# Second stage of a fused convolution and mixture-of-experts kernel: scales in batches, inverse roots on VectorE, x1 written into its rows

## The chip, the cores and the metric

The kernel runs on one core of a Trainium2 chip. The metric is the device time of one execution in microseconds, the median of several runs. The core has five engines with instruction streams of their own, which wait for each other through semaphores: TensorE (PE), VectorE (DVE), ScalarE (ACT), GpSimd (POOL) and SyncE (SP, which here only issues DMA transfers).

## What is computed

The reference, cut to what matters (`x` is 1 x 256 x 64 x 128, `protein_pair` 256 x 256 x 64, `compound_pair` 64 x 64 x 64):

```python
z = layernorm(_ln_c(x), ln_w, ln_b)
ab = sigmoid(z @ gate_w + gate_b) * (z @ lin_w + lin_b) * z_mask
g = sigmoid(z @ eg_w + eg_b)
block1 = einsum('bikc,bkjc->bijc', protein_pair, ab)
block2 = einsum('bikc,bjkc->bijc', ab, compound_pair)
x = x + g * (layernorm(block1 + block2, lnc_w, lnc_b) @ as_w + as_b) * z_mask     # "x1"

t = x.reshape(16384, 128)            # a mixture of 8 experts on each token, two of them chosen
u = _ln_t(t)
logits = u @ Wr + br
top_p, top_idx = top_k(softmax(logits), 2); weights = top_p / top_p.sum()
xn = layernorm(u)
xe = xn * ln_g[e] + ln_b[e]
y[e] = gelu(xe @ W1[e] + b1[e]) @ W2[e] + b2[e]
out = t + sum over the two chosen of weights * y
```

## The kernel before

The 256 rows i are cut into two halves of 128, which lie on the 128 partitions; a half has 64 columns j, so a half is 64 tokens on each partition. The program has three stages.

**Stage 1** (to 114 us) normalises x, makes `ab` and the gates g, and stores the gates in DRAM.

**Stage 2** runs for half 0 and then for half 1. It begins with the *block* part: TensorE transposes `ab` (line 1104, copied by ScalarE in line 591), then makes the sums block1 + block2 for 32 pairs of channels (lines 1128 and 1132). For each pair ScalarE copies a piece of `protein_pair` (line 604), and after every four pairs the sums into `B` (line 598). The block code is written out straight.

Then come 16 groups of TG = 4 columns, in a software pipeline (`pipeline` emits a head, a hardware loop over four groups at a time, and a tail). For a group n:

- VectorE takes bn_stats of its four columns of `B` (line 884) and makes the variance in a chain of small instructions, each of which waits for the one before (`statistics`, lines 897 to 916).
- GpSimd raises the variance to the power -0.5 (`power`, line 454).
- VectorE makes scale and shift with the mask (`deviations`, lines 939 to 943), which counts `b_ready`.
- ScalarE applies them (`norm_b`, line 622), TensorE transposes (`bT`, line 1141), ScalarE copies (`bT_copy`, line 617), TensorE multiplies by as_w (`as_mm`, line 1150).
- VectorE multiplies by the gate and adds x (`gate_b`, lines 949 and 951): that is x1 of the group, in the ring `gr` of four buffers. Gates and x are loaded by SyncE (`load_gates`, lines 346 and 348) four groups ahead.
- VectorE takes bn_stats of x1 (line 888) in the `statistics` of four steps later, and its inverse roots go through the same power on GpSimd and are written beside the row (lines 928 and 930).
- TensorE transposes x1 (`x1T_mm`, line 1157), ScalarE copies that (line 635) and also copies x1 into the `rows` to be sent (line 637); TensorE makes the logits (line 1164), ScalarE copies them (line 640).

In a step ScalarE issues bT_copy of the group before, then norm_b of this one, then x1T_copy and logit_copy of older ones.

**Routing** (`choose(b)`, lines 796 to 872, on VectorE) takes the two best experts of each token of a batch, and its place in the lists of expert pairs. It has three batches: half 0 whole, and half 1 cut at SPLIT = 28 columns. Each step of the chain counts the semaphore `tail`; ScalarE makes the weights by sigmoid (`weights`, line 649), TensorE the counts over partitions (`ranks`, lines 1090 and 1091). In half 0 weights(0) stands behind the whole second stage of ScalarE, ahead of half 1's copies of `ab`; ranks(0) stands on TensorE between half 1's transposes and its block. GpSimd then sends each row of 128 tokens to its places in DRAM with an indirect DMA: the 64 of half 0 by `move_rows` (line 464), the first AHEAD = 7 groups of four in the block part of half 1, the others in fours between the powers of half 1; the 64 of half 1 by `scatter` (line 475). VectorE's last step of a batch, `tail_done`, releases them.

Behind it the weights of the experts are loaded (SyncE, lines 359 to 364) and split into two f16 parts (lines 1004 and 1008 on VectorE, 1185 and 1186 on TensorE), a table of tiles is made (lines 966 to 988), and pad rows are stored (lines 369 and 375).

**Stage 3**, from line 387 on SyncE, loads tiles of tokens by that table and runs the experts on them. It starts when all rows have landed (lines 381 to 385).

Of the kernel before, what the change touches and what calls it, by code (L numbers as in the profile page):

```python
# [11 lines left out]
P = 128  # L12
NP, NC, E, C = 256, 64, 128, 64
IC = NP // P
TG = 4
# [26 lines left out]
X1LAG = 4  # L42
STEPS = GH + X1LAG


SPLIT = 28
BATCHES = ((0, 0, NC), (1, 0, SPLIT), (1, SPLIT, NC))
AHEAD = 7
# [81 lines left out]
def build(nc, x, pp, cp, z_mask, ln_w, ln_b, lnc_w, lnc_b, gate_w, gate_b, lin_w, lin_b, eg_w, eg_b,  # L130
          as_w, as_b, Wr, br, ffn_g, ffn_b, W1, b1, W2, b2, out, g_dram, row_dram, row2_dram):
    with ExitStack() as ctx:
# [20 lines left out]
        work = sb("work", [P, 5632])  # L153
        zh = work[:, 0:1024].rearrange("p (s t e) -> p s t e", s=2, t=TG)
# [7 lines left out]
        stats_ = sb("stats", [P, 96])  # L162
        mv_ = sb("mv", [P, 80])
        vv_ = sb("vv", [P, 24])
        rs_ = sb("rs", [P, 24])
        shift_ = sb("shift", [P, 8])
        stats2 = stats_[:, :].rearrange("p (s t v) -> p s t v", s=2, t=2 * TG)
        mv2 = mv_[:, :].rearrange("p (s v t) -> p s v t", s=2, v=5)
        vv2, rs2 = (a[:, :].rearrange("p (s t) -> p s t", s=2) for a in (vv_, rs_))
        shift2 = shift_[:, :].rearrange("p (s t) -> p s t", s=2)  # L170
        rsm_ = sb("rsm", [P, 8])
        rsm2 = rsm_[:, :].rearrange("p (s t) -> p s t", s=2)
# [42 lines left out]
        TAIL, FSTEPS = 25, 16  # L215
# [5 lines left out]
        class Choice:  # L221
# [4 lines left out]
            def __init__(self, space, nj, eqs, oh, rank, ohp, keep, m12, base):  # L226
                def take(start, size):
# [8 lines left out]
                self.base = take(base, NG)  # L236

# [13 lines left out]
        choices = [Choice(work, NC, 2048, 2560, 2048, 2944, 4224, 3584, 4672),  # L251
                   Choice(ABf, SPLIT, 4480, 4480 + NE * SPLIT, at, at + 2 * nk, at + 3 * nk, at + 4 * nk, at + 4 * nk + 10 * SPLIT),
                   Choice(work, NC - SPLIT, 0, 512, 1024, 2816, 3712, 4608, 5376)]
        at += 4 * nk + 10 * SPLIT + NG
        choices[2].keep = ABf[:, at:at + NG * (NC - SPLIT) // 2].bitcast(bf16).rearrange("p (g j) -> p g j", g=NG)
        at += NG * (NC - SPLIT) // 2
        pad = ABf[:, at:at + RB * ROW2].rearrange("p (b r) -> p b r", b=RB)
# [20 lines left out]
            "stat_done aggr w_var var_done rs_done b_step b_ready b_norm bT_psum bT_copied as_done as_mul x1_done "  # L278
            "x1T_psum x1T_copied x1_kept logit_psum logit_done "
            "rs_kept tail w_given rank_psum keep_set tail_done "  # L280
# [24 lines left out]
        def _(sp):  # L305
# [27 lines left out]
            for h in range(IC):  # L333
# [17 lines left out]
                def next_half(n, u):  # L351
# [9 lines left out]
            sp.dma_start(b1r, b1.rearrange("(o e) d -> o (e d)", o=1)).then_inc(fw_loaded, 16)  # L361
            sp.dma_start(gbn[0:NE, :], ffn_g).then_inc(fw_loaded, 16)
            sp.dma_start(gbn[NE:, :], ffn_b).then_inc(fw_loaded, 16)
            sp.dma_start(b2s, b2.rearrange("(o e) d -> o (e d)", o=1)).then_inc(fw_loaded, 16)
# [35 lines left out]
        def _(pool):  # L400
# [45 lines left out]
            for h in range(IC):  # L446
                def power(i, u, at_work):

                    lo, hi = 0 if at_work[0] else TG, 3 * TG if at_work[1] else TG
                    pool.wait_ge(s.var_done, i + (1 + STEPS * h))  # L450

                    if not isinstance(i, int) or i < GH + 2:
                        wait_reuse(pool, s.b_norm, i, 2, GH * h)
# [70 lines left out]
        def _(act):  # L524
# [63 lines left out]
            for h in range(IC):  # L588
# [3 lines left out]
                if h == 0:  # L592
                    act.wait_ge(s.cp_done, 2)
# [675 lines left out]
```

## Time and profile before

| what | us |
| --- | --- |
| median of three runs | 1115.79 |
| lowest and highest | 1111.58, 1116.46 |
| the profiled execution | 1117.39 |
| its span in the trace | 1115.5 |
| stage 1 | 0 to 114 |
| half 0: block, groups, routing | 114 to 269 |
| half 1: block, groups, routing, scatters | 258 to 514 |
| stage 3 | 517 to 1115.5 |

Times in the trace are microseconds from the start of the span of one profiled execution. A line of the timeline is a run of like instructions on one engine: start, length, engine, line of the kernel, operation, output and inputs, count, and in brackets how long the engine was idle before and what ended that. "issue" means that nothing which the profile shows was waited for. `SPq` is SyncE's queue of DMA issues. A matmul in f32 appears as more than one instruction. A line of the stages gives a stretch, its length, the busy time and count of each engine (PEld is TensorE's weight load), TensorE's granted clock as a share of full speed, and the DMA engines' share and rate. A line of the groups by line gives busy time, mean ns of one, and idle time before.

### The profile page before, as it was taken

Reading aid. Unit: us, or ns where it says so; the run is one execution under the profiler, and the core shown is the slowest. Engines: PE = TensorE matmul, PEld = TensorE weight load, DVE = VectorE, ACT = ScalarE, POOL = GpSimd, SP = SyncE. Lnnn points to the kernel's source line nnn. Section 1 sums busy time; section 2 is a strip of 40 time slices with the busy share of each in tenths; the row PEclk is TensorE's granted clock in tenths of the full one; section 3 lists DMA queues with packets and bytes.
Section 4 is the critical chain, followed back from the end, with each engine's and each line's share of the span. In section 5 each row is a group of like instructions: output and inputs, shape, how many; then the busy total and the mean of one; then the engine's idle time right before and its main releaser. Section 6 shows DMA issues by size and latency. Waiting matters only on the chain. (4 is left out here: it accounts for less than half of the span.)

```text
span 1115.5 us, 24898 instructions
## 1 busy us (share of the span) xinstructions
PE 801.3 (72%) x7186; PEld 678.2 (61%) x7187; DVE 632.5 (57%) x2187; ACT 595.3 (53%) x1247; POOL 568.6 (51%) x547
## 2 busy tenths in 40 slices
PE   3789876656373763562888788898758887898893
PEld 2678864556272652112777677787648777787783
DVE  5664128975007895632766566676526555556562
ACT  2678874546074554012656555565436556566561
POOL 4464014433708877773455555555525555555554
PEclk9999996898586887555999898899869899999897
DMA  9993125740112455232332323232132324333320
GB/s 249 333 269 112 29 80 172 218 135 18 54 31 94 129 159 181 80 122 69 95 103 87 98 89 102 93 98 95 66 106 83 108 84 113 97 93 109 97 83 20
DMA packets 124019, 124.21 MB, mean 111 GB/s; under 512 B 21886, under 2 KB 91415, under 8 KB 123963
## 3 DMA queue, kind: packets, MB, share of 16 engines
q1 hardware_dynamic: 90212, 80.24, 25.4%
q0 software_dynamic: 15296, 34.64, 8.8%
q10 hardware_dynamic: 18456, 8.67, 2.8%
q8 instruction: 26, 0.43, 0.2%
q14 instruction: 29, 0.24, 0.1%
HBM read 77.21 MB, written 48.68 MB: 113 GB/s over the span
## 5 line engine op out<-in xcount | busy, mean ns | idle before, releaser
L1038 DVE TENSOR_TENSOR rows<-ABz,rows 128x512 f16<-128x512 f32 x280 | 192.2, 691 | 137.3 <-ACT rows L691 96.4
L513 POOL DMA_INDIRECT row_dram<-PPb x140 | 158.8, 1134 | 146.7 <-DVE PPb L1047 109.1
L516 POOL DMA_INDIRECT out<-PPb x140 | 146.9, 1050 | 140.2 <-DVE PPb L1047 101.2
L690 ACT ACTIVATE ABz<-ps 128x512 f32<-128x512 f32 x280 | 171.4, 612 | 84.5 <-remote 52.4
L1240 PE MATMUL ps<-PPb,rows 128*128 x1120 | 195.3, 227 | 6.6 <-issue 6.5
L1239 PE MATMUL ps<-PPb,rows 128*128 x1120 | 196.4, 227 | 4.8 <-issue 4.7
L691 ACT ACTIVATE rows<-ps 128x512 f16<-128x512 f32 x280 | 172.7, 617 | 0.0
L1219 PE MATMUL ps<-B,PPb 128*128 128x256 f16 x560 | 161.2, 288 | 13.6 <-issue 13.6
L1242 PE MATMUL ps<-PPb,rows 128*128 x1120 | 162.3, 226 | 9.4 <-issue 9.0
L1220 PE MATMUL ps<-B,PPb 128*128 128x256 f16 x560 | 161.6, 289 | 6.4 <-issue 6.4
L1221 PE MATMUL ps<-B,PPb 128*128 128x256 f16 x560 | 161.9, 289 | 3.0 <-issue 2.6
L678 ACT ACTIVATE B<-ps 128x256 f16<-128x256 f32 x140 | 55.5, 397 | 183.4 <-PE ps L1198 119.1
L454 POOL TENSOR_TENSOR rs<-vv,half 128x12 f32<-128x12 f32 (+2 forms) x40 | 76.4, 1912 | 103.7 <-DVE vv L912 58.5
L1047 DVE SCALAR_TENSOR_TENSOR PPb<-ps,PPb 128x128 f32<-128x128 f32 x280 | 84.7, 345 | 67.5 <-remote 50.6
L1240 PEld LDWEIGHTS ps<-PPb,rows 128*128 128x128 f16 x1120 | 114.2, 102 | 11.9 <-issue 9.5
L1239 PEld LDWEIGHTS ps<-PPb,rows 128*128 128x128 f16 x1120 | 114.4, 102 | 7.9 <-issue 5.6
L1198 PE MATMUL ps<-Wr_ident,PPb 128*128 128x128 f32 x280 | 61.0, 297 | 78.8 <-DVE PPb L1022 34.0
L1242 PEld LDWEIGHTS ps<-PPb,rows 128*128 128x128 f16 x1120 | 90.9, 102 | 13.4 <-issue 13.4
L1132 PE MATMUL ps<-ABz,work 128*128 128x128 f32 x512 | 74.6, 286 | 18.4 <-issue 15.9
L1198 PEld LDWEIGHTS ps<-Wr_ident,PPb 128*128 128x128 f32 x280 | 31.0, 150 | 84.1 <-issue 36.3
L475 POOL DMA_INDIRECT row_dram<-rows,idx x64 | 67.5, 1055 | 26.1 <-issue 18.9
L1132 PEld LDWEIGHTS ps<-ABz,work 128*128 128x128 f32 x512 | 66.4, 199 | 22.7 <-issue 17.3
(233 smaller groups left out, 1546.0 us busy)
## 6 DMA issues: line engine op xcount, KB each, us to landing
PPb<-row_dram SPq DMA_DIRECT2D x70, 264.0 KB
PPb<-in_L_conv_protein_pair SPq DMA_DIRECT2D x32, 512.0 KB, 6.6
PPb<-row_dram SPq DMA_DIRECT2D x70, 136.0 KB
rows<-in_x SPq DMA_DIRECT2D x32, 256.0 KB, 6.5
g_dram<-work ACTq DMA_DIRECT2D x32, 256.0 KB, 2.4
work<-g_dram SPq DMA_DIRECT2D x32, 256.0 KB
ABT<-in_x SPq DMA_DIRECT2D x32, 256.0 KB
row_dram<-PPb POOLq DMA_INDIRECT x140
```

The source lines that it names most:

```text
L513: pool.indirect_dma_start(row2_dram, bass.IndirectOffsetOnAxis(ap=Rw[:, u, b, POS:POS + 1].bitcast(u32), axis=0), Rw[:, u, b, :], None, bo ...
L516: pool.indirect_dma_start(out_rows, bass.IndirectOffsetOnAxis(ap=Rw[:, u, b, TOK:TOK + 1].bitcast(u32), axis=0), Rw[:, u, b, 0:D], None, b ...
L690: act.activation(Hf[:, u % 2, q, :], full, ACT.Gelu, scale=1.0 / SCALE)
L691: act.activation(high[:, q * H:(q + 1) * H], full, ACT.Gelu, scale=1.0 / SCALE).then_inc(h_done[q], 1)
L1038: dve.tensor_tensor(rest[:, part], Hf[:, u % 2, q, :], high[:, part], ALU.subtract).then_inc(h_parts[q], 1)
L1132: i = pe.matmul(o, ppc[:, c // 2 % 4, d, k, :], beside_zeros(k, c + d, d), start=False, stop=(d == 1 and k == IC - 1))
L1219: pe.matmul(o, w(0, k), xTp[:, u % 5, 0, :], start=True, stop=False)
L1220: pe.matmul(o, w(0, k), xTp[:, u % 5, 1, :], start=False, stop=False)
L1221: i = pe.matmul(o, w(1, k), xTp[:, u % 5, 0, :], start=False, stop=True)
L1239: pe.matmul(o(b), hk(0, k, b), w(0, k), start=False, stop=False)
L1240: pe.matmul(o(b), hk(1, k, b), w(0, k), start=False, stop=False)
L1242: i = pe.matmul(o(b), hk(0, k, b), w(1, k), start=False, stop=(k == HC - 1 and b == RB - 1))
```

## The change

- Statistics of `B` are taken for the half as a whole, in two batches: the first HEAD = 4 groups (16 columns) and the other 48 columns (`stat_b`, `scale_b`). Each batch is one chain that ends in scale and shift for all its columns. The inverse root is made on VectorE from the bits of the number (a shift and a subtraction from a magic constant) and three Newton steps. GpSimd's power is gone, and so are `statistics`, `deviations` and `power`.
- `gate_b` writes x1 straight into `rows` (in half 1 after a wait for the moves of the row before), and takes bn_stats of it at once. The copy in line 637 is gone. The scales of x1 are made at the head of `choose`, for the whole batch, in 16 chained steps more.
- The second stage's loops are written out. Logits come four groups behind the norm on both engines (before, five on TensorE and six on ScalarE). In a step ScalarE issues norm_b, then bT_copy of the group before, then x1T_copy and logit_copy.
- weights(0) moves from the end of half 0 into ScalarE's copies of half 1's block, and ranks(0) behind the first eight pairs of that block on TensorE.
- SPLIT goes from 28 to 32; choose(1) stands behind gate_b(10), and weights(1) and ranks(1) behind step 13.
- AHEAD goes from 7 to 10. GpSimd's other moves of half 0 then follow in one run; the scatters follow in one run for each batch.
- SyncE issues the loads of the experts' weights in the middle of half 1's gate loads, and a gate load waits for x1_done in place of two later events. TensorE's first four folds of W1 stand ahead of the table's matmul.

The diff, cut to its core:

```diff
-X1LAG = 4
-STEPS = GH + X1LAG
-SPLIT = 28
+HEAD = 4
+SPLIT = 32
-AHEAD = 7
+AHEAD = 10
+MAGIC = float(0x5F3759DF)
...
-        TAIL, FSTEPS = 25, 16
+        STATS = 16
+        TAIL, FSTEPS = STATS + 23, 16
...
                 def load_gates(n, u):
-                    wait_reuse(sp, s.x1_kept, n, 4, GH * h)
-                    wait_reuse(sp, s.x1T_psum, n, 4, GH * h)
+                    wait_reuse(sp, s.x1_done, n, 4, GH * h)
...
+                for n in range(GH):
+                    load_gates(n, n % 4)
                     if h == 0:
                         pp_piece(1, n)
-                pipeline(sp, GH, 4, [(0, load_gates), (0, next_half)], depth=4)
-            sp.dma_start(W1s, W1.rearrange("e d h -> d e h")).then_inc(fw_loaded, 16)
-            sp.dma_start(W2s, W2.rearrange("e (k p) d -> p e k d", p=P)).then_inc(fw_loaded, 16)
...
+                    if h == 1 and n == GH // 2:
+                        sp.dma_start(W1s, W1.rearrange("e d h -> d e h")).then_inc(fw_loaded, 16)
+                        sp.dma_start(W2s, W2.rearrange("e (k p) d -> p e k d", p=P)).then_inc(fw_loaded, 16)
...
-                    pool.tensor_tensor(rs2[:, u % 2, lo:hi], vv2[:, u % 2, lo:hi], half[:, 0:hi - lo], ALU.pow).then_inc(s.rs_done, 1)
...
-                    for i in range(STEPS):
-                        power(i, i % 2, [i < GH, i >= X1LAG])
-                        if i % 2 == 0 and AHEAD + i // 2 < GH:
-                            move_rows(AHEAD + i // 2)
-                        if i == GH:
-                            pool.wait_ge(s.tail_done, 2)
-                        if i >= GH:
-                            scatter(TG * (i - GH), TG * (i - GH + 1))
-                    scatter(TG * X1LAG, SPLIT)
+                    for g in range(AHEAD, GH):
+                        move_rows(g)
+                    pool.wait_ge(s.tail_done, 2)
+                    scatter(0, SPLIT)
                     pool.wait_ge(s.tail_done, 3)
                     scatter(SPLIT, NC)
...
+                if h:
+                    act.wait_ge(s.tail, 1)
...
                         blk_copy(q // 4 - 1)
+                        if h and q == 10:
+                            weights(0)
...
-                    act.activation(rows[:, bass.ds(n * TG, TG), 0:D], gr[:, u, :, :], ACT.Copy).then_inc(s.x1_kept, 1)
...
-                pipeline(act, GH, 4, [(0, await_norm), (1, bT_copy), (0, norm_b),
-                                      (6, await_logit), (4, x1T_copy), (6, logit_copy)],
-                         after=(GH - 1, lambda: weights(1)) if h else None)
+                for t in range(GH + 4):
+                    if t < GH:
+                        norm_b(t)
+                    if 0 <= t - 1 < GH:
+                        bT_copy(t - 1)
+                    if 0 <= t - 3 < GH:
+                        x1T_copy(t - 3)
+                    if 0 <= t - 4:
+                        logit_copy(t - 4)
+                    if h and t == SPLIT // TG + 5:
+                        weights(1)
...
+                dve.wait_ge(s.x1_stat, GH * h + j1 // TG)
...
+                tail(dve.tensor_scalar(y.bitcast(i32), v.bitcast(i32), 1, None, ALU.arith_shift_right))
+                tail(dve.tensor_scalar(y.bitcast(i32), y.bitcast(i32), -1.0, MAGIC, ALU.mult, ALU.add))
+                for _ in range(3):
+                    tail(dve.tensor_tensor(sq, y, y, ALU.mult))
+                    tail(dve.tensor_tensor(sq, sq, hv, ALU.mult))
+                    tail(dve.scalar_tensor_tensor(y, sq, 1.5, y, ALU.add, ALU.mult))
...
+                def stat_b(j0, j1):
+                    for j in range(j0, j1):
+                        i = dve.bn_stats(bst[:, j, :], B[:, j, :])
+                    return i
+                def scale_b(j0, j1, i):
+                    nj = j1 - j0
+                    st = bst[:, j0:j1, :]
...
+                    bstep(i)
+                    dve.tensor_tensor(m1, st[:, :, 1], st[:, :, 4], ALU.add)
+                    dve.tensor_tensor(m2, st[:, :, 1], st[:, :, 4], ALU.subtract)
+                    bstep(dve.tensor_tensor(m4, st[:, :, 2], st[:, :, 5], ALU.add))
+                    dve.tensor_scalar(m1, m1, -0.5, None, ALU.mult)
+                    bstep(dve.tensor_tensor(m2, m2, m2, ALU.mult))
+                    bstep(dve.scalar_tensor_tensor(m4, m2, C / 4.0, m4, ALU.mult, ALU.add))
+                    bstep(dve.tensor_scalar(m4, m4, 1.0 / C, 1e-5, ALU.mult, ALU.add))
...
+                    for _ in range(3):
+                        bstep(dve.tensor_tensor(sq, y, y, ALU.mult))
+                        bstep(dve.tensor_tensor(sq, sq, hv, ALU.mult))
+                        bstep(dve.scalar_tensor_tensor(y, sq, 1.5, y, ALU.add, ALU.mult))
+                    bstep(dve.tensor_tensor(bsc[:, 0, j0:j1], y, mask, ALU.mult))
+                    bstep(dve.tensor_tensor(m1, m1, bsc[:, 0, j0:j1], ALU.mult))
+                    dve.tensor_tensor(bsc[:, 1, j0:j1], m1, mask, ALU.add).then_inc(s.b_ready, 1)
+                def gate_b(n):
...
+                    if h:
+                        dve.wait_ge(moved[n % 4], (n // 4) * (16 * TG) + 16 * TG)
...
+                    dve.tensor_tensor(rows[:, n * TG:(n + 1) * TG, 0:D], gr[:, n % 4, :, :], xk[:, n % 4, :, :], ALU.add).then_inc(s.x1_done, 1)
+                    dve.wait_ge(s.x1_done, n + (1 + g0))
+                    for t in range(TG):
+                        i = dve.bn_stats(x1st[:, n * TG + t, :], rows[:, n * TG + t, 0:D])
+                    i.then_inc(s.x1_stat, 1)
+                scale_b(0, HEAD * TG, stat_b(0, HEAD * TG))
+                stat_b(16, 32)
+                gate_b(0)
+                stat_b(32, 48)
+                gate_b(1)
+                scale_b(HEAD * TG, NC, stat_b(48, NC))
+                for n in range(2, GH):
+                    gate_b(n)
+                    if h and n == SPLIT // TG + 2:
+                        choose(1)
...
-                if h:
-                    ranks(0)
...
+                    if h and m == 1:
+                        ranks(0)
...
-                pipeline(pe, GH, 4, [(0, bT), (1, as_mm), (3, x1T_mm), (5, logit)],
-                         after=(GH - 1, lambda: ranks(1)) if h else None)
+                for t in range(GH + 4):
+                    if t < GH:
+                        b_trans(t)
+                    if 0 <= t - 1 < GH:
+                        as_mm(t - 1)
+                    if 0 <= t - 3 < GH:
+                        x1T_mm(t - 3)
+                    if 0 <= t - 4:
+                        logit(t - 4)
+                    if h and t == SPLIT // TG + 5:
+                        ranks(1)
```

## Rows read from the trace of the kernel before

**Rows 1.** Stages: busy us (count) of PE, PEld, DVE, ACT, POOL; clock; DMA; GB/s

```profile
160.00:247.50 87.50, 53.76 (x292) 44.47 (x293) 73.09 (x420) 45.39 (x128) 37.82 (x20) 0.82 0.65 192
...
264.50:280.00 15.50, 15.00 (x128) 14.64 (x129) 4.49 (x7) 14.44 (x15) 8.13 (x9) 1.00 0.10 33
280.00:309.70 29.70, 8.74 (x26) 5.94 (x25) 0.00 (x0) 4.07 (x5) 19.04 (x20) 0.55 0.14 49
```

**Rows 2.** Timeline, ScalarE, steady steps of half 0

```profile
179.33 0.38 ACT L617 ACTIVATE work<-ps 128x256 f32<-128x256 f32 x1 [2.85 <-DVE shift L943]
...
230.98 0.38 ACT L617 ACTIVATE work<-ps 128x256 f32<-128x256 f32 x1 [1.43 <-DVE shift L943]
```

**Rows 3.** Timeline, GpSimd and then TensorE, block stage of half 1

```profile
269.44 1.23 POOL L464 DMA_INDIRECT row_dram<-rows,idx  x1 [12.05 <-DVE rows L872]
...
303.88 0.96 POOL L464 DMA_INDIRECT row_dram<-rows,idx  x1 [0.30 <-issue]
...
280.31 0.27 PE L1132 MATMUL ps<-ABz,work 128*128 128x128 f32 x1 [0.22 <-issue]
281.01 0.27 PE L1132 MATMUL ps<-ABz,work 128*128 128x128 f32 x1 [0.43 <-issue]
...
309.68 1.65 PE L1132 MATMUL ps<-ABz,work 128*128 128x128 f32 x6 [1.34 <-ACT work L604]
```

**Rows 4.** Timeline, several engines, half 1 from the last sums to the last scatter

```profile
330.62 1.03 ACT L598 ACTIVATE B<-ps 128x512 f32<-128x512 f32 x1 [1.98 <-PE ps L1132]
...
409.46 0.39 DVE L816 TENSOR_TENSOR work<-work,rows 128x224 f32<-128x224 f32 x1
...
422.61 0.96 POOL L475 DMA_INDIRECT row_dram<-rows,idx  x1 [7.27 <-DVE rows L872]
...
513.08 0.96 POOL L475 DMA_INDIRECT row_dram<-rows,idx  x1 [0.30 <-issue]
```

**Rows 5.** Timeline, VectorE and ScalarE, half 0's first norm and its routing

```profile
160.01 0.60 DVE L884 BATCH_NORM_STATS2 stats<-B 128x6 f32<-128x64 f32 x4 [42.40 <-ACT B L598]
...
163.67 1.43 ACT L622 ACTIVATE work<-B,shift,rsm 128x64 f32<-128x64 f32 x4 [3.70 <-DVE shift L943]
...
247.53 0.69 DVE L816 TENSOR_TENSOR work<-work,rows 128x512 f32<-128x512 f32 x1 [4.10 <-ACT work L640]
...
257.58 0.46 ACT L649 ACTIVATE rows<-work 128x64 f32<-128x64 f32 x2 [10.08 <-DVE work L835]
```

**Rows 6.** VectorE: two lines of 160 to 247.5 us, then timeline near 457

```profile
L888 DVE BATCH_NORM_STATS2 stats<-work 128x6 f32<-128x128 f32 x64 | 13.8, 278 | 0.1
L951 DVE TENSOR_TENSOR work<-work,ABT 128x512 f32<-128x512 f32 x16 | 11.1, 692 | 0.5
...
456.99 0.17 DVE L970 TENSOR_SCALAR work<-work 128x14 int32<-128x14 int32 x1
457.20 0.17 DVE L971 CAST work<-work 128x14 f32<-128x14 int32 x1
```

**Rows 7.** Timeline, ScalarE and TensorE, a step before routing batch 1, one behind

```profile
409.77 1.42 ACT L622 ACTIVATE work<-B,shift,rsm 128x64 f32 x4
...
412.09 0.18 ACT L640 ACTIVATE work<-ps 128x32 f32 x1
...
411.52 1.03 PE L1150 MATMUL ps<-asz,work 128*128 128x256 f32 x4
...
412.82 1.06 PE L1164 MATMUL ps<-Wr_ident,work 128*128 128x128 f32 x8
...
423.07 2.04 PE L1150 MATMUL ps<-asz,work 128*128 128x256 f32 x4 [5.26 <-DVE work L949]
```

**Rows 8.** Timeline, SyncE's queue, GpSimd and VectorE beside the scatters

```profile
464.32 21.02 SPq L375 DMA_DIRECT2D row_dram<-ABz  x14
...
462.35 4.99 POOL L475 DMA_INDIRECT row_dram<-rows,idx  x1 [0.30 <-issue]
...
461.62 4.88 DVE L1004 SCALAR_TENSOR_TENSOR PPb<-PPb 128x512 f16<-128x512 f32 x8
```

More of the change, by code:

```diff
@@ L159, in build @@
         gr = work[:, 3584:5632].rearrange("p (s t e) -> p s t e", s=4, t=TG)
[L162 to L172, printed above, removed]
+        bsc = sb("bsc", [P, 2, NC])
         half = sb("half", [P, XB * TG])
@@ L593, in _, with weights @@
                     act.wait_ge(s.cp_done, 2)
+                def weights(b):
+                    _, j0, j1 = BATCHES[b]
+                    act.wait_ge(s.tail, TAIL * b + STATS + 15)
+                    for col, scale in ((WLO, 1.0), (WHI, -1.0)):
+                        a = act.activation(rows[:, j0:j1, col:col + 1].rearrange("p j o -> p (j o)"), choices[b].m12[:, DL, :],
+                                           ACT.Sigmoid, scale=scale)
+                    a.then_inc(s.w_given, 1)
                 act.wait_ge(pp_loaded[h], 16 * 16)
+                if h:
+                    act.wait_ge(s.tail, 1)
                 def blk_copy(m):
@@ L669, in _ @@
                     a.then_inc(s.am_done, 1)
-                weights(2 * h)
+                    weights(2)
             for e in range(NE):
@@ L811, in choose @@
+                sh, dv = (rows[:, j0:j1, q:q + 1].rearrange("p j o -> p (j o)") for q in (SH, RS))
+                dve.tensor_scalar(dv, y[:, 1, :], 1.0, None, ALU.mult)
+                tail(dve.tensor_tensor(sc[:, 0, :], sc[:, 0, :], y[:, 1, :], ALU.mult))
+                assert tails[0] == TAIL * b + STATS
+                dve.tensor_scalar(sh, sc[:, 0, :], 1.0, None, ALU.add)
                 dve.wait_ge(s.logit_done, GH * h + j1 // TG)
-                dve.wait_ge(s.x1T_copied, GH * h + j1 // TG)
@@ L953, in _, with bstep @@
-                pipeline(dve, GH, 4, [(X1LAG, gate_b), ((0, X1LAG), statistics), ((1, X1LAG + 1), deviations)],
-                         after=(GH, lambda: choose(1)) if h else None)
+                steps = [0]
+                def bstep(i):
+                    i.then_inc(s.b_step, 1)
+                    steps[0] += 1
+                    dve.wait_ge(s.b_step, steps[0] + h * 2 * 18)
+                def stat_b(j0, j1):
+                    for j in range(j0, j1):
+                        i = dve.bn_stats(bst[:, j, :], B[:, j, :])
+                    return i
@@ L1175, in _, with fold @@
                     ranks(2)
+            def fold(e):
+                pe.matmul(ps[e % 4][:, :], Am[:, e, :], W1s[:, e, :], start=True, stop=False)
+                pe.matmul(ps[e % 4][:, :], mean16, b1r[:, e * H:(e + 1) * H], start=False, stop=True).then_inc(s.ft_setup, 1)
+            pe.wait_ge(s.am_done, 1)
+            for e in range(4):
+                fold(e)
             pe.wait_ge(s.Q_done, 1)
```

216 lines of the change are left out of this document (79 added, 137 removed).

## The prediction

> **What bounds the kernel now.** I read the busy time by stage first [rows 1]. No engine is full in the second stage: in 160 to 247.5 us VectorE works 73.09 of 87.5 us, TensorE 53.76, ScalarE 45.39, GpSimd 37.82, so a group of sums costs a round trip between engines, not one engine's time. The ScalarE rows say which [rows 2]: a bT copy waits on the `shift` of VectorE's line 943, and the twelve of the steady part, the first at 179.33 and the last at 230.98 us, come 51.65 / 11 = 4.70 us apart. That loop runs VectorE, GpSimd's power, VectorE, ScalarE. Second, the block stage of half 1: 15.5 us up to 280.0 hold 128 matmuls, the next 29.7 us only 26 [rows 1]. Beside them lie GpSimd's 28 row moves, from 269.44 to 303.88 + 0.96 us; from 280.31 on TensorE starts an instruction every 0.70 us (281.01 is the next) with "issue" as what ended its idle time, and it is back at work at 309.68 [rows 3]. The last sums of the half reach B at 330.62 + 1.03 = 331.65 us [rows 4]; call this E1. Third, the way out: routing batch 1 begins at 409.46, the first scatter goes at 422.61, the 64th at 513.08 [rows 4]. Stage 3 starts when they have landed; the diff doesn't touch it.
>
> So the end is E1, plus E1 to the first scatter (422.61 - 331.65 = 91.0 us), plus 64 scatters, plus a constant.
>
> **Half 0 up to its routing.** Before, the first norm_b waited 3.70 us behind the block, for two groups' chains and a power, and began at 163.67 [rows 5]. Now it waits for 16 bn_stats and one chain with 18 waits. A wait on VectorE's own last result costs 0.21 us from start to start at this size (456.99 to 457.20) [rows 6]. Four bn_stats of 64 columns take 0.60 us [rows 5], so about 0.13 each in a row, an estimate that takes the drain off. 16 x 0.13 + 18 x 0.21 + 0.2 for the unwaited ones = 6.1: first norm_b at 166.1, **2.4 us later**. norm_b(0), norm_b(1) and bT_copy(0) in ScalarE's new order (1.42 + 1.42 + 0.38) and as_mm(0) put gate_b(0) at +11.0 us behind the block; as_mm I take at 1.7, since after a pause of 5.26 us the same four matmuls took 2.04 instead of 1.03, as at half the clock [rows 7]. The second chain, 48 wide, stands behind gate_b(0), 16 bn_stats, gate_b(1), 16 bn_stats: twice 1.4 + 0.9 + 2.1 (gate, statistics of x1, sums [rows 6]), then 18 x 0.25 and 0.2: +24.5, and norm_b(4) at **+24.7**, 184.65 us.
>
> **The steady step.** The power and the chain leave the loop; VectorE keeps 2 x 0.69 us of gate_b and 0.9 of statistics (four of 0.278, overlapping) [rows 6], 2.35 a group. But the diff also turns ScalarE's order round: norm_b(t) now stands ahead of bT_copy(t-1), while as_mm(t-1) and all that TensorE has queued behind it (x1T, logits) wait for that copy, and the last ScalarE step waits for the logits. The new loop: norm_b 1.42, bT_copy 0.38, as_mm and x1T 412.82 - 411.52 = 1.30, logits 1.06, logit_copy 0.18 [rows 2, 7]. That is 4.34; three hand-overs of about 0.1 make 4.6. Ends: 4.3, if they overlap the drains, and 5.0, if some steps run at the slower clock. So the main edit gains almost nothing per step: one loop takes the place of another. The removed copy of x1 lay beside the old loop and gives nothing by itself.
> Steps 4 to 15 end at 184.65 + 12 x 4.6 = 239.85. bT_copy, as_mm, gate_b and statistics of the last group add 3.75: 243.6. Sixteen new chained steps on 64 and 128 columns at 0.25 to 0.3, with nine unwaited, add 5.6: the logits of routing batch 0 start at 249.3, before at 247.53 [rows 5], **+1.8 us** (-1.8 with steps of 4.3, +6.6 with 5.0).
>
> **Block of half 1.** ScalarE's copies of abT stood behind weights(0), which waited 10.08 us for the routing, to 257.58 [rows 5]. weights(0) now stands among the block's copies, so they follow the closing steps (one of 3.0 us, three of 1.06 + 0.18 + hand-overs = 1.5), at 247.4; the block's matmuls start at about 255 instead of 264.5, **9.5 us earlier**. ranks(0), now behind the first eight pairs, comes at about 264, when the routing needs it. Routing ends at about 269.6, as before, and 40 moves instead of 28 follow at 34.44 / 27 = 1.27 us [rows 3], 269.9 to 320.5.
> What TensorE does beside these moves is the largest unknown. Bounds: with no stall 32 pairs of about nine matmuls, at 1.12 us each (128 in 15.5 us [rows 1]), and some start-up end E1 at 293. With the pace of the row, held from 275 (as long behind the first moves as its code is ahead) to 3 us past the last move, with some three pairs done meanwhile, 11 pairs are left: 323.5 + 12.3 + 1.0 = 337. A start of the stall some us either way makes it 331 to 340. I take **337, 5.5 us later**, since the only burst of this density beside TensorE's straight code shows a stall over most of its length: the 9.5 us gained are lost because the burst is 12 moves, 15.2 us, longer.
> The Trainium skill speaks against this: its "Runtime: NRT & Kernel Launch", section "Instruction fetch mechanics", says that a sequencer streams straight code by itself, with the cost of crossing a 16 KiB block "mostly hidden". By it TensorE is not held and E1 is 293; the trace disagrees from 280 to 308 us. It is rival B.
>
> **E1 to the first scatter.** norm_b(4) at +24.7, as above. as_mm(10) is behind seven steps and one norm_b and bT_copy: 24.7 + 7 x 4.6 + 1.8 + 0.86, and gate_b and statistics 2.3: +62. Then the 16 steps on 32 and 64 columns, 4.4. Then routing and weights: before 422.61 - 409.46 = 13.1 with a wait at the end for row moves, which now end at +33; with 32 columns instead of 28 I take 12.3. First scatter at +78.9 instead of +91.0: **-12 us**, nearly all because the batch is cut loose after gate_b(10). GpSimd's 24 remaining moves (before 36, in fours between powers) go in one run behind the block, ahead of the groups that need them. On SP the W1, W2 and bias loads now stand between the gate loads; gates are asked for four groups ahead, 18 us, and I cost this at nothing; with the cover gone it is one step, 4.6 us.
>
> **The scatters.** Before, 90.5 us for 64, with three powers between them and one scatter of 4.99 us [rows 4, 8]. 63 x 1.27 + 5 = 85: **-5.4 us**. The second batch's routing, at about +107, is ready before GpSimd is through the first 32 (+119). Folds, table and pads have to end by then too; they ended earlier before, and W1 now comes sooner.
> The long scatter lies beside VectorE's 4.88 us on line 1004 [rows 8]. The Trainium skill's "SBUF — State Buffer", section "SBUF: two separate sides", says that GpSimd can't write DMA descriptors while VectorE holds the shared port in a two-port mode. This pair agrees, and by that rule Newton steps beside the moves would lengthen them; the moves in these rows that lay beside the routing didn't, so the sum has nothing for it.
>
> **Sum**, on the profiled execution (1117.39 us): +5.5 - 12 - 5.4 = -11.9, 1105.5. The median of the runs shown is 1.6 lower (1115.79): **1104 us**.
>
> **Rivals.** A is the above, 0.38; its own range is 1097 (steps of 4.3, E1 at 331) to 1111 (5.0, 340). B, 0.28: TensorE is not held beside the moves, or shortly: E1 at 293, 44 us before A's, 1060; half a stall gives 1082. For it: the stall began only 10.9 us into the burst, so it hangs on more than the burst, and all code now lies elsewhere. Against: the rows. C, slower, 0.27: the 24 moves in one run behind E1 hold the second stage's code, which was loops and is straight now, as they held TensorE. VectorE alone has some 128 instructions there; at 0.70 us instead of about 0.4 or less that is up to the burst's 30 us, and I take 13 to 21: 1117 to 1125. It makes the kernel slower from 12 us on. For: SP too took 21.02 us for 14 issues beside scatters [rows 8]. Against: VectorE went at 0.21 us a step beside scatters [rows 6]. D, 0.07: steps of 5.2 us, because TensorE rests more and its clock falls (2.04 against 1.03 [rows 7]); twelve steps ahead of E1 and seven behind it make +11, 1115.
>
> **How the numbers follow.** 1104 is the likeliest. The range takes in most of B and half of C: 1062 to 1122. Within 0.5%, about what a measurement of this kernel can tell from no change, is 1110 to 1121. Faster: A nearly whole, B, 0.62. Same: A's end, half of C, D, 0.18. Slower: 0.20.
>
> **What the profile after would show.** First norm_b 6 us behind the block; steps of 4.6 us in which ScalarE waits for TensorE's logits and no longer for `shift`; no power on GpSimd; block matmuls from 255; "issue" pauses of 0.70 us on TensorE to 320 and last sums near 337 (B: 293); the first scatter 79 us later (C: 92 or more, with such pauses on VectorE or ScalarE); 64 scatters in 85 us. The prediction is wrong if the steps come under 4.2 us, or if TensorE is full beside the moves.

## The result, and the profile after

The changed kernel takes 1139.34 us in the median (1130.69 to 1143.59) beside 1116.43 us for the kernel before on the same chip: **1.0185 times as long, 95% interval 1.0143 to 1.0228**. The forecast was 1104 and the range ended at 1122; "faster" had 0.62, and it is slower. The profiled execution has a span of 1139.1 us, 23.6 more than before.

The stretches that the prediction summed (its constant is the last two rows), worked out from the traces of both executions:

| stretch | before | forecast | after |
| --- | --- | --- | --- |
| last sums of half 1 in B ("E1"), us | 331.65 | 337 | 335.32 |
| E1 to the first scatter | 91.0 | 78.9 | 95.4 |
| first to 64th scatter | 90.5 | 85 | 109.0 |
| 64th scatter to the first load of stage 3 | 3.9 | 3.9 | 3.2 |
| stage 3 | 598.5 | 598.5 | 596.1 |

The differences are +3.7, +4.5, +18.5, -0.7 and -2.4, together 23.6. The forecast was -11.9 for the sum, so it missed by 35.5 us: 16.5 in the second row, 23.9 in the third, -1.8 and -3.1 in the others. The block came where it was forecast, and the loss lies in the two stretches behind it. The last sums of half 1, on ScalarE, end at 334.29 + 1.03 = 335.32:

```profile
334.29 1.03 ACT L590 ACTIVATE B<-ps 128x512 f32<-128x512 f32 x1 [2.28 <-PE ps L1120]
```

The stages of half 1 (columns as in [rows 1]):

```profile
267.80:278.00 10.20, 10.20 (x92) 10.15 (x92) 0.00 (x0) 9.84 (x11) 7.94 (x8) 1.00 0.15 49
278.00:324.00 46.00, 11.85 (x38) 8.60 (x37) 0.00 (x0) 4.00 (x4) 30.63 (x32) 0.54 0.15 50
324.00:335.30 11.30, 9.93 (x64) 9.44 (x62) 0.00 (x0) 8.60 (x9) 0.92 (x3) 0.75 0.01 2
335.30:347.50 12.20, 3.67 (x11) 2.78 (x12) 8.28 (x55) 5.85 (x19) 9.40 (x13) 0.55 0.65 218
347.50:376.50 29.00, 3.67 (x14) 2.75 (x12) 12.90 (x67) 0.98 (x3) 14.37 (x15) 0.56 0.23 75
...
440.00:482.00 42.00, 10.00 (x51) 8.97 (x50) 7.95 (x34) 2.83 (x9) 23.53 (x25) 0.59 0.12 42
```

In three stretches the other engines do little while GpSimd sends DMAs: 278 to 324 (38 matmuls in 46 us, the answer to [rows 3]), 347.5 to 376.5 (3 instructions of ScalarE in 29 us), and 440 to 482 (9 of ScalarE and 34 of VectorE in 42 us). The first was there before; the other two are new.

The second one, from the timeline of ScalarE, then VectorE ("remote" in brackets: the profile names no engine of this core that ended the idle time):

```profile
347.51 0.37 ACT L617 ACTIVATE work<-ps 128x256 f32<-128x256 f32 x1
370.27 0.60 ACT L622 ACTIVATE work<-ps 128x512 f32<-128x512 f32 x1 [22.39 <-remote]
376.56 1.43 ACT L611 ACTIVATE work<-B,bsc 128x64 f32<-128x64 f32 x4 [5.69 <-DVE bsc L917]
...
349.27 1.47 DVE L890 BATCH_NORM_STATS2 work<-B 128x6 f32<-128x64 f32 x11
351.91 0.23 DVE L890 BATCH_NORM_STATS2 work<-B 128x6 f32<-128x64 f32 x1 [1.17 <-issue]
352.62 0.23 DVE L890 BATCH_NORM_STATS2 work<-B 128x6 f32<-128x64 f32 x1 [0.48 <-issue]
354.04 0.23 DVE L890 BATCH_NORM_STATS2 work<-B 128x6 f32<-128x64 f32 x1 [1.20 <-issue]
```

VectorE's bn_stats, which need nobody, come 0.13 us apart up to 350.7 and then at 351.91, 352.62, 354.04: multiples of 0.70 us, the pace that TensorE had in [rows 3]. ScalarE does nothing for 22.39 us, though TensorE's transposes for it were done at 351. norm_b(4), ScalarE's row at 376.56, waits for the end of VectorE's second chain and comes 41.2 us behind E1; in half 0, where GpSimd sends nothing, the same row comes 25.0 us behind the block (below; 24.7 was forecast).

GpSimd's moves and scatters, then who releases the second batch:

```profile
336.35 0.96 POOL L450 DMA_INDIRECT row_dram<-rows,idx  x1 [0.15 <-issue]
...
365.40 0.95 POOL L450 DMA_INDIRECT row_dram<-rows,idx  x1 [0.30 <-issue]
430.76 0.95 POOL L461 DMA_INDIRECT row_dram<-rows,idx  x1 [64.40 <-DVE rows L875]
...
469.89 0.95 POOL L461 DMA_INDIRECT row_dram<-rows,idx  x1 [0.30 <-issue]
495.00 0.95 POOL L461 DMA_INDIRECT row_dram<-rows,idx  x1 [24.16 <-DVE rows L875]
...
539.74 0.95 POOL L461 DMA_INDIRECT row_dram<-rows,idx  x1 [0.31 <-issue]
...
475.75 0.20 ACT L626 ACTIVATE work<-ps 128x32 f32<-128x32 f32 x1 [16.22 <-remote]
...
482.14 0.42 DVE L821 TENSOR_TENSOR work<-work,ABz 128x256 f32<-128x256 f32 x1 [13.83 <-ACT work L626]
```

Scatters 1 to 32 go from 430.76 to 469.89 without a gap. In that run ScalarE's logit copies stop (16.22 us), so VectorE's second routing has its last logits only at 482.14, and GpSimd waits 24.16 us for it. These rows answer to [rows 4].

### The profile page after: what moved, and what is told of

It is laid out like the page before. It is cut to its first block, busy times and chain, and to the rows that moved or that the text cites. A ratio compares the mean times of both kernels' runs of the same rounds, so it can differ in the third digit from the quotient of the medians.

```text
span 1139.1 us, 23787 instructions
## 1 busy us (share of the span) xinstructions
PE 787.6 (69%) x7186; PEld 667.2 (59%) x7187; DVE 600.7 (53%) x1819; ACT 578.2 (51%) x1215; POOL 493.3 (43%) x507
## 4 chain that ended last, share of the span: by engine, by line
PE 56%; issue 16%; DVE 11%; ACT 5%; another core or an unknown queue 5%; POOL 4%; DMA 1%; SPq 1%; DVEq 0%; ACTq 0%; POOLq 0%
PE ps L1222 5%; PE ps L1224 5%; PE ps L1223 5%; PE ps L1242 5%; PE ps L1120 5%; PE ps L1245 5%; PE ps L1243 5%; PE ps L1071 5%; PE ps L1201 3%; POOL row_dram L461 3%; ACT work L611 2%; PE ps L1140 2%; PE ps L1154 2%; PE ps L1236 1%
## 5 line engine op out<-in xcount | busy, mean ns | idle before, releaser
L493 POOL DMA_INDIRECT row_dram<-PPb x140 | 162.0, 1157 | 139.2 <-DVE PPb L1037 101.5
L1243 PEld LDWEIGHTS ps<-PPb,rows 128*128 128x128 f16 x1120 | 113.3, 101 | 15.4 <-issue 13.3
L1242 PEld LDWEIGHTS ps<-PPb,rows 128*128 128x128 f16 x1120 | 113.1, 101 | 14.5 <-issue 12.4
L461 POOL DMA_INDIRECT row_dram<-rows,idx x64 | 66.9, 1045 | 107.5 <-DVE rows L875 88.6
L1245 PEld LDWEIGHTS ps<-PPb,rows 128*128 128x128 f16 x1120 | 89.7, 101 | 10.8 <-issue 10.7
L596 ACT ACTIVATE work<-PPb 128x512 f32<-128x512 f32 x64 | 64.8, 1088 | 38.9 <-remote 38.9
L450 POOL DMA_INDIRECT row_dram<-rows,idx x64 | 61.6, 962 | 43.2 <-DVE rows L875 24.1
```

Of the source, the lines that this page charges most:

```text
L493: pool.indirect_dma_start(row2_dram, bass.IndirectOffsetOnAxis(ap=Rw[:, u, b, POS:POS + 1].bitcast(u32), axis=0), Rw[:, u, b, :], None, bo ...
L1242: pe.matmul(o(b), hk(0, k, b), w(0, k), start=False, stop=False)
L1243: pe.matmul(o(b), hk(1, k, b), w(0, k), start=False, stop=False)
L1245: i = pe.matmul(o(b), hk(0, k, b), w(1, k), start=False, stop=(k == HC - 1 and b == RB - 1))
```

## The experiments

Below, a *hold* is a stretch in which an engine's instructions come 0.70 us or a multiple of it apart, or not at all, though what they need is there. Theory 1 at the start: an engine that fetches instructions while GpSimd's indirect DMAs follow one another gets one instruction every 0.70 us until the run ends. Theory 2: a run of more than some 10 us holds every engine that runs straight code, whenever it fetched. Rivals: VectorE's added work, late gates, or TensorE's own trouble in the block.

**Breaking up the 24 moves.**

```diff
                     for g in range(AHEAD, GH):
+                        pool.wait_ge(s.x1_done, GH + 2 * (g - AHEAD))
                         move_rows(g)
```

> One edit to the changed kernel: each four of the 24 row moves behind half 1's block waits for two more groups of x1 (so fours about 8.7 us apart instead of one run of 30 us). Theory 1: an engine that fetches instructions while GpSimd's row moves follow one another without a gap gets one instruction every 0.70 us until the run of moves ends; then ScalarE and VectorE are not held from 348 to 370 us, norm_b(4) comes 25 us behind the block's last sums instead of 42, the first scatter 79 to 82 us behind them instead of 95, and the kernel takes about 1124 us (-15). The hold beside the scatters (second batch released 24 us late) stays. Rival: the second stage is late because of the work put on VectorE, or of the gate loads; then the idle times stay and the time is 1139.

Measured: 1122.31 us, 17 below the changed kernel, 1.0052 of before (1.0018 to 1.0087). ScalarE's norm_b(4):

```profile
360.54 1.43 ACT L612 ACTIVATE work<-B,bsc 128x64 f32<-128x64 f32 x4 [8.94 <-DVE bsc L918]
```

That is 25.5 us behind E1 (335.04) instead of 41.2, and the first scatter is at 420.37, 85 us behind E1 instead of 95.4 (79 to 82 expected; five of the seven steps behind norm_b(4) take 4.7 to 6.6 us, where the changed kernel has 4.33 in all but the first). The second batch's release still comes 22.54 us after GpSimd is free. VectorE's work and the gate loads are the same as in the changed kernel, so they were not the cause; the unbroken run was.

**The same run, later.**

```diff
+                    pool.wait_ge(s.x1_done, GH + 2)
                     for g in range(AHEAD, GH):
                         move_rows(g)
```

> One edit to the changed kernel: the same 24 row moves in one run, but the run begins when gate_b(1) of half 1 is done (about 352 us) instead of right behind the block. ScalarE's and VectorE's fetches of instructions (345 to 350 us) then lie ahead of the run. Theory 1 (a fetch inside a run is what starts the hold): no hold, norm_b(4) 25 us behind the block, about 1124 us. Theory 2 (a run of over 10 us holds every engine that runs straight code, whenever that began): a hold from about 364 us to the run's end at 383, and a loss of 10 to 16 us as in the changed kernel, 1134 to 1140 us.

Measured: 1140.9 us. The run goes from 353.28 to 384; the trace's instruction queue moves nothing between 350 and 400 us, and yet (VectorE, ScalarE):

```profile
383.83 0.69 DVE L924 TENSOR_TENSOR work<-ps,work 128x512 f32<-128x512 f32 x1 [16.38 <-issue]
...
372.51 0.20 ACT L627 ACTIVATE work<-ps 128x32 f32<-128x32 f32 x1 [6.00 <-remote]
387.38 0.60 ACT L623 ACTIVATE work<-ps 128x512 f32<-128x512 f32 x1 [13.09 <-remote]
```

Both are held from about 367 us, 14 us into the run, to its end, but for three instructions of ScalarE from 372.51 on. Theory 1 falls, as far as that queue's records go; theory 2 stands.

**All moves behind the block** (`AHEAD = 0`).

> AHEAD = 0 in the changed kernel: all 64 row moves stand behind half 1's block. If the moves are what holds TensorE in the block: its matmuls run from 251 us without pauses of 0.70 us, and the last sums are copied at 290 to 296 us instead of 335. The run of 64 moves then lasts from about 297 to 378 us, and holds the second stage all that time: norm_b(4) at 355 to 384, first scatter 54 us behind it, 1120 to 1146 us in all. If the block is slow for another reason (its own fetches, protein_pair copies): last sums at 325 or later.

Measured: 1142.37 us (one run). The end of the block, and ScalarE behind it:

```profile
288.84 1.03 ACT L590 ACTIVATE B<-ps 128x512 f32<-128x512 f32 x1 [1.25 <-PE ps L1120]
...
331.30 0.60 ACT L622 ACTIVATE work<-ps 128x512 f32<-128x512 f32 x1 [28.59 <-remote]
375.39 1.43 ACT L611 ACTIVATE work<-B,bsc 128x64 f32<-128x64 f32 x4 [43.50 <-remote]
```

E1 is 289.87, 45 us earlier, so TensorE's stall in the block is the moves' doing and nothing of its own. The 64 moves behind it then hold ScalarE for 28.59 us, and VectorE so that the last steps of its second chain come 1.40 us apart (359.29 to 373.29), for which ScalarE waits 43.50 us: norm_b(4) is 85.5 us behind E1. The hold went where the run went.

**A break in every run.** One 128x8 power on scratch after every sixth move or scatter:

```diff
+                def pause():
+                    sent[0] += 1
+                    if sent[0] % 6 == 0:
...
+                        pool.tensor_tensor(idle[:, :], K8[:, :], half[:, 0:NE], ALU.pow).then_inc(s.paused, 1)
...
                                                 rows[:, j, :], None).then_inc(moved[n % 4], 16)
+                        pause()
```

> The changed kernel with one thing added: after every sixth row move or scatter GpSimd does one 128x8 power (1.7 us, on scratch), so that no run of its DMAs is longer than 7.6 us. Theory 2 (a run of more than about 10 us without a break holds the other engines' instructions): no holds at all. The block of half 1 ends with its last sums at about 290 us as with AHEAD = 0 (288.84 + 1.03 there) instead of 335; norm_b(4) 25 us later; moves take 64 x 1.27 + 10 x 1.9 = 100 us, to 368; the first batch's routing ends at about 372; 64 scatters in 100 us, last at 472 instead of 540: about 1072 us. Rival (the count of moves, or their bytes, slow the others, not the unbroken run): holds as before, 1139 to 1150 us.

Measured: **1081.15 us**, 0.968 of before (0.9634 to 0.9727). ScalarE, at the end of the block and later beside the moves:

```profile
290.66 1.02 ACT L602 ACTIVATE B<-ps 128x512 f32<-128x512 f32 x1 [1.25 <-PE ps L1132]
...
353.41 0.20 ACT L638 ACTIVATE work<-ps 128x32 f32<-128x32 f32 x1 [2.40 <-remote]
```

E1 is 290.66 + 1.02 = 291.68, norm_b(4) 25.4 us later (317.10), the first scatter at 377.36, the last at 481.53. That is 9 us more than expected, and the last scatter is as much later. The long holds are gone, but not every short one: ScalarE's logit copy at 353.41 comes 2 us after TensorE is done, and four steps between 336 and 360 us take 4.7 to 6.6 us.

**A shorter thing in the break**: a memset of 8 columns in place of the power.

> e5_pause with a memset of 8 columns (about 0.1 us) in place of the power. If any other GpSimd instruction between the DMAs breaks the run: as e5_pause or 15 us better, 1057 to 1075 us. If it needs time without DMAs: holds as in the changed kernel, 1130 to 1145 us.

Measured: 1144.6 us (one run). GpSimd in this kernel:

```profile
274.10 0.96 POOL L460 DMA_INDIRECT row_dram<-rows,idx  x1 [0.31 <-issue]
275.06 0.12 POOL L450 MEMSET idle<- 128x8 f32 x1
275.37 0.97 POOL L460 DMA_INDIRECT row_dram<-rows,idx  x1 [0.18 <-issue]
```

The memset fits into the 0.30 us that lies between two DMAs anyway (275.37 - 274.10 = 1.27, the pitch without it), so it breaks nothing: last sums at 335.90. Another instruction alone is no break.

**The kernel before, with the power in its 28 block moves.**

> The kernel before, with the same power after every sixth of the 28 row moves in half 1's block. If the run of moves is what held TensorE there: block matmuls from 264.5 us without pauses of 0.70 us, last sums at about 301 us instead of 331.65, everything behind it the same, about 1086 us. If TensorE's stall has another cause: 1115 to 1120 us.

Measured: 1090.64 us, 0.978 of before (0.9739 to 0.9822). ScalarE at the end of the block:

```profile
305.13 1.02 ACT L610 ACTIVATE B<-ps 128x512 f32<-128x512 f32 x1 [3.33 <-remote]
```

Its last sums are at 306.15 instead of 331.65 (301 expected; a short hold of 3.33 us is left). So the kernel before carried 25 us of this stall in its block.

**Only the new runs broken.** As with the power after every sixth, but the 40 moves in the block stay in one run (the edit against that kernel).

```diff
                                                 rows[:, j, :], None).then_inc(moved[n % 4], 16)
-                        pause()
+                        if n >= AHEAD:
+                            pause()
```

> The changed kernel with the power after every sixth of the moves behind the block and of the scatters, but the run of 40 moves in the block kept in one piece, as the kernel before had its 28. It shows what the change is worth where only its new runs are broken. The sum of the prediction without rival C: last sums at 335, first scatter 79 to 85 us later, 64 scatters in 100 us with the breaks, last at 514 to 520: about 1115 to 1120 us, near the kernel before. If the second batch or something else than the holds is late: over 1125 us.

Measured: 1126.64 us, 1.0116 of before (1.0036 to 1.0196), 7 to 12 us over what was expected. First scatter 84.0 us behind E1 (418.79 and 334.76), 64 scatters in 102.7 us; the breaks cost the scatters about 18 us against the 85 that were forecast for an unbroken run. Stage 3 takes 602.2 us in this execution, 3.7 more than before, which no edit here explains. Without the price of the breaks it would be about 1109 us, an estimate, 4 under the kernel before on the same chip (1113.29), where A's sum had 12: its sign comes back and part of its size, but no run has unbroken scatters without a hold. With the price there is nothing left of it, since the block's longer run eats what the block gained.

**How long a run, or how many DMAs in a time?** The power after every 16th and, in the kernel with the new order below, after every ninth; then a memset of 344 columns after each.

> e5_pause with the power after every 16th DMA (runs of 20 us) instead of every sixth. If a hold begins 11 to 14 us into a run and ends at the break: about a third of each run is held, TensorE's block ends some 15 us later than in e5_pause (305 instead of 291), about 1090 to 1110 us. If the share of time without DMAs counts, not the run: as the changed kernel, over 1130 us. If any break now and then is enough: 1075 to 1082 us.

> e8_pause_order with the power after every ninth DMA (runs of 11.4 us) instead of every sixth. If no hold begins within 11 us of a run: fewer breaks, 64 scatters in 93 us instead of 100, about 1050 us (-7). If holds begin earlier than that: pauses of 0.70 us at the ends of runs, 1057 to 1075 us.

> e5_pause with the time between the DMAs spread evenly: a memset of 344 columns (about 0.4 us) after every DMA instead of a power after every sixth, so 1.54 us from one to the next and nearly the same rate (0.65 per us; 0.65 with every sixth, 0.69 with every ninth, 0.73 with every 16th, 0.79 in an unbroken run). If the rate over some microseconds decides (something is drained more slowly than 0.79 DMAs per us): no holds, last sums of half 1 at about 291 us, 1075 to 1090 us. If it needs a gap of 1.7 us or more for the other engines to be served: holds throughout, last sums at 335 or later, over 1140 us.

Measured: 1128.75 us (one run) with every 16th, 1072.17 with every ninth (0.9612 of before, 0.9541 to 0.9683; 1057.23 with every sixth and the same order), 1074.85 with even spacing (0.9657, 0.9612 to 0.9702). TensorE beside the first break of the runs of 16, which GpSimd has from 287.09 to 288.77, and then beside the first run of nine, which ends at 262.7:

```profile
277.41 0.59 PE L1128 MATMUL ps<-CPz,ABT 128*128 128x128 f32 x2
278.44 0.58 PE L1132 MATMUL ps<-ABz,work 128*128 128x128 f32 x3 [0.45 <-issue]
...
286.94 0.37 PE L1132 MATMUL ps<-ABz,work 128*128 128x128 f32 x1 [0.83 <-issue]
288.34 0.59 PE L1132 MATMUL ps<-ABz,work 128*128 128x128 f32 x2 [1.03 <-issue]
...
302.56 0.60 PE L1128 MATMUL ps<-CPz,ABT 128*128 128x128 f32 x2 [1.74 <-issue]
```

```profile
263.60 0.27 PE L1132 MATMUL ps<-ABz,work 128*128 128x128 f32 x1 [0.20 <-issue]
264.30 0.38 PE L1132 MATMUL ps<-ABz,work 128*128 128x128 f32 x2 [0.43 <-issue]
```

With runs of 20 us the hold begins at 278, 11 us into the run (266.89), and the break of 1.68 us doesn't end it. With runs of 11.4 us it begins at 263.4, 12 us after the first move (251.34); the last sums are at 291.61 instead of 274.91 with every sixth in the same order. With even spacing there is no gap over 0.6 us between two DMAs, and no hold; behind the block the steps stay at 4.33 us beside the moves (331.49 to 357.49), where breaks after every sixth left some longer:

```profile
269.93 0.97 POOL L460 DMA_INDIRECT row_dram<-rows,idx  x1 [0.17 <-issue]
270.90 0.40 POOL L450 MEMSET idle<- 128x344 f32 x1
271.46 0.97 POOL L460 DMA_INDIRECT row_dram<-rows,idx  x1 [0.16 <-issue]
...
289.34 1.03 ACT L602 ACTIVATE B<-ps 128x512 f32<-128x512 f32 x1 [1.25 <-issue]
```

So theory 2 has to be mended: what fits all of these is not the unbroken run but the rate of these DMAs over some ten microseconds, and the long holds set in between 0.65 and 0.69 DMAs per us. Their count, packets and bytes were not varied apart from each other. In order of rate (DMAs per us, and when half 1's last sums reach B, in kernels that differ in this alone):

| in GpSimd's stream | rate | last sums |
| --- | --- | --- |
| a memset of 0.40 us after each | 0.65 | 290.37 |
| a power after every sixth | 0.65 | 291.68 |
| a power after every 16th | 0.73 | 332.13 |
| a memset of 0.12 us after every sixth | 0.79 | 335.90 |
| nothing | 0.79 | 335.32 |

**What sets the step.** ScalarE's order of before in the kernel with paced moves:

```diff
                 for t in range(GH + 4):
-                    if t < GH:
-                        norm_b(t)
                     if 0 <= t - 1 < GH:
                         bT_copy(t - 1)
+                    if t < GH:
+                        norm_b(t)
```

> e1_paced_moves with ScalarE's order of before: bT_copy(t-1) ahead of norm_b(t). If the step of 4.33 us is the loop norm_b, bT_copy, as_mm, x1T, logits, logit_copy: norm_b leaves it, steps of about 3.3 us, half 0's routing 12 us earlier, 7 us less from norm_b(4) to the first batch of half 1, and about 1105 us (-19 against e1_paced_moves). If the steps hang on something else (VectorE's 2.35 us, TensorE's clock): steps over 4 us and the same time as e1_paced_moves.

Measured: 1141.92 us, 20 more than with the paced moves alone. TensorE and ScalarE in half 0:

```profile
207.68 0.44 PE L1132 MATMUL ps<-Wr_ident,work 128*128 128x128 f32 x2 [1.88 <-ACT work L612]
207.96 1.03 PE L1141 MATMUL ps<-asz,work 128*128 128x256 f32 x4
...
205.94 0.38 ACT L618 ACTIVATE work<-ps 128x256 f32<-128x256 f32 x1
206.20 1.43 ACT L612 ACTIVATE work<-B,bsc 128x64 f32<-128x64 f32 x4
...
210.44 0.38 ACT L618 ACTIVATE work<-ps 128x256 f32<-128x256 f32 x1
```

Seven of the eleven steps of half 0 behind norm_b(4) are 4.50 us, not 3.3, and four are 5.9 to 6.2. The bT copy is early now, but as_mm isn't: ahead of it TensorE has the transpose of the newer group (line 1132), and that waits 1.88 us for norm_b. So norm_b is still in the loop, and bT_copy is added to it. TensorE also runs at a lower clock: in half 0 (165 to 240 us) 0.82 is granted, where the changed kernel has 0.88; in half 1 (395 to 412 us) it is 0.80, beside 0.82 with the paced moves alone, as_mm takes from 1.03 to 1.92 us, and gate_b comes 5.56 us apart (372.94 to 378.50). That is what the prediction's rival D described. With TensorE's order changed too, on top of the breaks after every sixth:

```diff
                 for t in range(GH + 4):
-                    if t < GH:
-                        b_trans(t)
                     if 0 <= t - 1 < GH:
                         as_mm(t - 1)
...
                     if 0 <= t - 4:
                         logit(t - 4)
+                    if t < GH:
+                        b_trans(t)
```

> e5_pause with bT_copy(t-1) ahead of norm_b(t) on ScalarE and, on TensorE, as_mm(t-1), x1T(t-3), logits(t-4) ahead of b_trans(t). With ScalarE's order alone the step was no shorter, since TensorE's b_trans(t) stood ahead of as_mm(t-1) and waits for norm_b(t). If that was why: the loop is bT_copy 0.36, as_mm 0.87, x1T 0.44, logits 0.9, b_trans 0.4 and hand-overs, steps of about 3.3 us instead of 4.33; half 0's routing 12 us earlier, 7 us less to the first scatter, 5 us less to the second batch: about 1052 us, 20 under e5_pause. If the steps don't shorten: the same as e5_pause within 5 us.

Measured: **1057.23 us, 0.9474 of before (0.9437 to 0.9511)**, 24 less than with the breaks alone. Two bT copies on ScalarE:

```profile
205.52 0.39 ACT L629 ACTIVATE work<-ps 128x256 f32<-128x256 f32 x1
...
208.68 0.39 ACT L629 ACTIVATE work<-ps 128x256 f32<-128x256 f32 x1
```

The step is 3.16 us. This is the best version tried: half 1's last sums at 274.91, the first scatter at 354.46. The new order with even spacing was not tried.

## Why the prediction was wrong

**The failed step** is that the runs of DMAs on GpSimd were priced at nothing for the engines beside them, in two terms of the sum. The first is the choice between A and C under "E1 to the first scatter": GpSimd's 24 remaining moves "go in one run behind the block", and I left them out of the sum (rival C, 0.27). They held VectorE and ScalarE from 351 to 370 us and put norm_b(4) at +41.2 instead of +24.7: 16.5 us, inside C's 13 to 21. From norm_b(4) to the first scatter it took 54.2 us, as forecast (the terms written out there add up to 78.6, not 78.9). C's total, 1117 to 1125, was still too low, and the range with it.

**What no rival had**, and the larger term (109.0 us where 85 were forecast), is the same thing at the scatters. "The second batch's routing, at about +107, is ready before GpSimd is through the first 32 (+119)": it was released at +159.4 (494.7), and GpSimd stood idle for 24 us. I had taken the run of scatters as a transfer that only follows the routing; it also holds the engines that prepare the next batch. Before, three powers lay among the first thirteen of these DMAs, up to 442.60, and VectorE had finished the second routing at 456.6, 14 us into the unbroken rest. I booked the removed power as time saved on GpSimd (-5.4 us in the scatters) and never as spacing lost.

**The evidence that I weighed wrongly** was "VectorE went at 0.21 us a step beside scatters" [rows 6], which I set against C. The powers had spaced those scatters until 442.60, so the row at 456.99 lay 14 us into its run, where holds begin, and VectorE's next instructions, up to 16 us into it, were not held either:

```profile
459.00 0.17 DVE L983 TENSOR_SCALAR work<-work 128x2 f32<-128x2 f32 x1
```

A hold doesn't meet all engines at once. In the changed kernel's first scatters (from 430.76) ScalarE waits 5.73 us for nothing that shows before 445.55, while VectorE still runs at 0.1 to 0.3 us a step from 452.91 to 455.54 and comes 1.4 us apart only behind that:

```profile
456.84 0.23 DVE L811 TENSOR_TENSOR ABz<-ABz 128x64 f32<-128x64 f32 x1 [1.07 <-DVE ABz L813]
```

So [rows 6] couldn't speak against C; that VectorE would have been held a little later in it is not shown. SP's 21.02 us for 14 issues [rows 8] was a better witness, though a weak one: the same 14 issues take 13.95 us with the scatters spaced evenly and 14.89 with breaks after every sixth, so 6 to 7 of the 21 were a hold.

**What held.** First norm_b, TensorE's part and the second chain: ScalarE's first norm after the block's last copy (159.02 us in the profile after) and norm_b(4) are 6.3 and 25.0 us behind it, where 6.1 and 24.7 were forecast:

```profile
158.00 1.02 ACT L590 ACTIVATE B<-ps 128x512 f32<-128x512 f32 x1 [1.25 <-PE ps L1120]
165.34 2.76 ACT L611 ACTIVATE work<-B,bsc 128x64 f32<-128x64 f32 x8 [6.32 <-DVE bsc L917]
...
184.05 1.44 ACT L611 ACTIVATE work<-B,bsc 128x64 f32<-128x64 f32 x4 [9.15 <-DVE bsc L917]
...
190.33 1.42 ACT L611 ACTIVATE work<-B,bsc 128x64 f32<-128x64 f32 x4
...
233.66 1.42 ACT L611 ACTIVATE work<-B,bsc 128x64 f32<-128x64 f32 x4
```

The ten steps from 190.33 to 233.66 are 4.33 us each, the low end of 4.3 to 5.0, which the prediction had for hand-overs that overlap the drains. So the main edit gains 0.37 us a step, as little as was said, and no longer by `shift`. The cause was named with one link missing: ScalarE's order is only half of the loop, TensorE's queue the other half (the runs on the step show both). Block matmuls came at 251 (255), E1 at 335.32 (337): the block's gain was lost to the longer run, as forecast. The long scatter beside VectorE's work of line 1004 (994 in the changed kernel) returned, 5.09 us beside 4.88; that these instructions of VectorE run in a two-port mode no run shows.

**Rival B** asked whether TensorE is held at all. It was, as in [rows 3]; with the moves out of the way or spaced its block ended at 289.87 to 291.68, where 293 was worked out. The Trainium skill's "Runtime: NRT & Kernel Launch", section "Instruction fetch mechanics", calls the cost of crossing a block of straight code "mostly hidden"; where GpSimd sends no moves the trace agrees (with `AHEAD = 0` TensorE works 40.93 of the 45 us from 245 to 290). Beside dense indirect DMAs TensorE is held all the same, so B, drawn from that sentence, falls; whether it is instructions that it waits for, no run shows.

**What stays open** is what the other engines wait for at 0.70 us an instruction. The runs show the rate at which it sets in, not the resource. All code that was held is written out straight; no run has a hardware loop beside a dense run of these DMAs, so whether loops are spared is not tested.

## What to carry to other kernels

Before an engine's work is removed, ask what it spaced: the power kept the row moves apart, and without it two new stalls cost more than the change could gain. Runs of GpSimd's indirect DMAs beside other engines' work belong spaced (here 1.5 us from one to the next, or fours on a semaphore of the work they accompany), and a profile with "issue" or "remote" gaps that are multiples of one length on several engines is the sign. When a loop over engines is to be shortened, write down the queue order of every engine in it, since a copy moved ahead on one engine gains nothing while its reader stands behind another wait.

## What the runs showed of the hardware

- Beside GpSimd's indirect DMAs of 128 rows at 0.79 per us, TensorE, VectorE and ScalarE fall, the first of them 11 to 15 us after the first DMA, to instructions 0.70 us apart or multiples of it; VectorE once only after 26 us (430.76 to 456.84). At 0.65 per us, evenly spaced, they don't; with a gap of 1.7 us after six, pauses of 2 to 3 us are left (2.40 at 353.41).
- A hold at 0.73 per us goes on through gaps of 1.7 us.
- In the kernel before this stall already took 25 us (1090.64 us with its block moves spaced, 1117.13 without, on the same chip).
- A memset of 8 columns between two such DMAs is free: it takes 0.12 of the 0.30 us between them.
